# One pass over the second norm, indexer and rotation becomes one pass per batch, with the second batch's rotation inside the attention units

### What does this kernel compute?

```python
x = x + attn_a(layernorm(x))          # linear attention, no softmax
x = x + ffn(layernorm(x))             # 8 experts, top-1 routing, W1 and W2
x = x + attn_b(layernorm(x))          # below
x = x + ffn(layernorm(x))             # the same experts' weights again

def attn_b(x):                        # x: 2 batches x 1024 tokens x 128; 16 heads of 8; 4 indexer heads of 32
    q_I, k_I = x @ W_Iq.T, x @ W_Ik.T
    gate = sigmoid(q_I . k_I + gate_bias)              # per batch and indexer head, 1024 x 1024
    sel = the 32 largest gates of each row (first 4 keys always in), causal
    q, k = rotary(x @ W_q.T), rotary(x @ W_k.T)        # x*cos + swapped*sin
    v = (x @ W_v.T) * sigmoid(x @ W_gv.T)
    o = softmax(q k / sqrt(8), where sel) @ v
    return (o * sigmoid(x @ W_go.T)) @ W_o.T
```

### What does the change do?

The stretch before the units is done for batch one first. Its indexer rows are copied by DMA from one place of SBUF to another, and the first two or three units' logits, exponentials and keys are made between the rotations. ScalarE evicts the rotation products of batch two unchanged; GpSimd rotates and splits them in 38 steps spread over the first 14 units. The zeroing of the stacked operands goes from ScalarE after the experts to GpSimd at the start. Gated values go from VectorE to GpSimd, with one more copy by ScalarE. The searches' buffers (KEY, EXPK, PROB) lie where the experts' weights were; these are loaded a second time behind the units. Inside the units, banks 0 to 3 are handed out in turn, and logits are made in slot 6 and not in slot 1 of the eight.

```diff
+def spread_banks():
+    fills = []
...
+    held, since = [None] * 4, [-4, -3, -2, -1]
+    bank_of, held_by = {}, {}
+    for k, what in enumerate(fills):
+        n = 2 if what[0] == "logits" else 1
+        b = min(range(5 - n), key=lambda b: max(since[b:b + n]))
+        bank_of[what] = b
+        held_by[what] = [o for o in dict.fromkeys(held[b:b + n]) if o]
+        held[b:b + n], since[b:b + n] = [what] * n, [k] * n
+    return bank_of, held_by
...
-PARTS = 6
+PARTS = 4
...
+LATE = [(i, part) for i in range(NR, 2 * NR) for part in range(7 if ROPES[i][0] == 0 else 12)]
+LATE_STEPS = 14
...
-        EXPK = [arena[:, 1024 * i:1024 * (i + 1)] for i in range(2)]
-        KEY = [arena[:, 2048 + 1024 * i:2048 + 1024 * (i + 1)] for i in range(3)]
-        PROB = [arena[:, 5120 + 512 * i:5120 + 512 * (i + 1)] for i in range(4)]
+        KEY = [W1f[:, 1024 * i:1024 * (i + 1)] for i in range(3)]
+        EXPK = [W2f[:, 1024 * i:1024 * (i + 1)] for i in range(2)]
+        PROB = [W2f[:, 2048 + 512 * i:2048 + 512 * (i + 1)] for i in range(4)]
...
         def stage_indexer(sp, n):
-            s = n % 2
-            for o, dst in ((0, IQ[s]), (1, IK[s])):
+            s, b, hi = n % 2, n // IDX_HEADS, n % IDX_HEADS
+            for o, dst in ((0, IQ), (1, IK)):
+                src = big[D_IDX * hi:D_IDX * (hi + 1), o, b * SEQ:(b + 1) * SEQ]
...
+            for i in range(NR):
+                store_stacks(i)
+            sp.wait_ge(consts_set, 3)
+            stacks_stored(0)
+            stage_heads(sp, 0)
+            stage_heads(sp, 1)
+            sp.wait_ge(v_ready, QT)
+            stage_values(sp, 0)
+            stage_values(sp, 1)
...
+                if n == 2:
+                    for i in range(NR, 2 * NR):
+                        store_stacks(i)
+
+            sp.wait_ge(bias_ready, NU)
+            sp.dma_start(W1s[:, :, :], W1.rearrange("e p f -> p e f")).then_inc(experts_loaded, 16)
+            sp.wait_ge(pv_step, KB_BASE[NU] * HPI)
+            sp.dma_start(W2s[:, :, :, :], W2.rearrange("e (c p) d -> p e c d", p=P)).then_inc(experts_loaded, 16)
...
+            third_part(0)
+            third_part(1)
+            key(0)
+            third_part(2)
+            key(1)
+            third_part(3)
+            for t in range(TILES):
+                gated_value(t)
+
+            for j in range(NU + LAG_MAX):
                 if 0 <= j - LAG_BIAS < NU:
                     bias(j - LAG_BIAS)
+                for n in share(range(len(LATE)), LATE_STEPS, j):
+                    late_rope(n)
+                if 0 <= j - LAG_MAX < NU:
+                    max_parts(j - LAG_MAX)
                 if j + AHEAD < NU:
                     key(j + AHEAD)
-                if 0 <= j - LAG_MAX < NU:
-                    max_parts(j - LAG_MAX)
...
-            for s in range(2):
-                act.copy(QSw[s], zero[:, 0:1].to_broadcast([P, 2048])).then_inc(zero_rows_set, 1)
-                act.copy(KS[s].rearrange("p a n -> p (a n)"), zero[:, 0:1].to_broadcast([P, 2048])).then_inc(zero_rows_set, 1)
...
+            deviations(2, 3)
+            transposed(2, 3)
+            first_part(2)
+            second_part(1)
+            early_expk(0)
+            early_expk(1)
+            first_part(3)
+            second_part(2)
+            second_part(3)
+            for t in range(TILES):
+                gates(t)
...
+            early_expk(2)
+            indexer_rows(2)
+            indexer_rows(3)
+            for i in range(NR, 2 * NR):
+                evict_rope(i)
...
+            rotate(0)
+            rotate(1)
+            rest(0)
+            experts_back(0, 3)
+            rotate(2)
+            rest(1)
+            rotate(3)
+            rest(2)
+            rest(3)
...
-                    if r == 1 and j + AHEAD < NU:
+                    if r == 6 and AHEAD0 <= j + AHEAD < NU:
                         indexer(j + AHEAD)
```

More of the change, by code:

```diff
@@ L89 @@
 AHEAD = 2
+AHEAD0 = AHEAD + 1
 LAG_BIAS, LAG_MAX, LAG_ROWS, LAG_PV, LAG_OUT = 1, 2, 3, 4, 5
@@ L97, in share @@
     return items[len(items) * r // slots:len(items) * (r + 1) // slots] if 0 <= r < slots else []
+def spread_banks():
+    fills = []
+    for j in range(NU + LAG_MAX):
+        m = j - LAG_MAX
+        n = MX_BASE[m + 1] - MX_BASE[m] if 0 <= m < NU else 0
+        for r in range(SLOTS8):
+            for i in share(range(n), 6, r):
+                fills += [("step", MX_BASE[m])] if i == 0 else []
+                fills += [("first", MX_BASE[m] + i)] + ([("step", MX_BASE[m] + i + 1)] if i + 1 < n else [])
+            if r == 6 and AHEAD0 <= j + AHEAD < NU:
+                fills += [("logits", j + AHEAD)]
+    held, since = [None] * 4, [-4, -3, -2, -1]
[7 more added lines that the diff above has]
+    return bank_of, held_by
+BANK_OF, HELD_BY = spread_banks()
 _first = -(-CAP // P)
@@ L124, in __init__, with add @@
         self.index, self.engine, self.nth, self.count = {}, [], [], {"act": 0, "dve": 0}
-    def add(self, key, engine):
+    def add(self, key, engine, reads=1):
         self.index[key] = len(self.engine)
         self.engine.append(engine)
-        self.count[engine] += 1
+        self.count[engine] += reads
         self.nth.append(self.count[engine])
@@ L226, in hybrid_block @@
         OALL = XNT[:, :].rearrange("p (n t c) -> p n t c", n=PAIRS, t=QT)
-        GO = big[:, 0, :].rearrange("p (t d) -> p t d", d=D)
-        SG = [sb(f"SG{i}", [P, D]) for i in range(2)]
+        GO = XN
+        SG = [arena[:, 9216 + 128 * i:9216 + 128 * (i + 1)] for i in range(4)]
+        VR = [(G, M)[i // 2][:, i % 2, :] for i in range(4)]
+        RAW = ([YT[0][:, :], YT[1][:, :], W1f[:, 3072:3584], W1f[:, 3584:4096]]
+               + [arena[:, 7168 + 512 * i:7168 + 512 * (i + 1)] for i in range(4)])
         rcos = arena[:, 0:1024]
@@ L241, in hybrid_block @@
         GAIN = [sb(f"GAIN{i}", [P, 512]) for i in range(2)]
-        larger = sb("larger", [P, 512], BF16)
+        larger = [sb(f"larger{i}", [P, 512], BF16) for i in range(2)]
         dsum = [sb(f"dsum{i}", [P, 4, 64]) for i in range(2)]
@@ L293, in hybrid_block @@
         sg_ready, v_ready = sem("sg_ready"), sem("v_ready")
-        zero_rows_set, stack_ready = sem("zero_rows_set"), sem("stack_ready")
         staged_idx = [sem(f"staged_idx{s}") for s in range(2)]
-        staged_qkv = [sem(f"staged_qkv{s}") for s in range(2)]
+        staged_qk = [sem(f"staged_qk{s}") for s in range(2)]
+        staged_v = [sem(f"staged_v{s}") for s in range(2)]
         ld_ready, expk_ready, key_ready, top_step, bias_ready = (
@@ L362, in hybrid_block, with plan_idx, plan_rope, plan_early_logits @@
         plan_ffn(0)
-        plan_xt(2)
-        for c in range(GROUPS):
+        def plan_idx(c):
             for o in range(2):
                 bk.add(("idx", o, c), "act")
[L367 to L372, removed]
+        def plan_rope(i, engine):
+            bk.add(("rope", i), engine)
+            bk.add(("ropesw", i), engine)
+        def plan_early_logits(j):
+            for half in range(2):
+                bk.add(("early", j, half), "act")
+            assert bk.index["early", j, 0] % 8 < 7
+        bk.add(("xT", 2, 0), "act")
+        bk.add(("xT", 2, 1), "act")
+        plan_idx(0)
+        plan_idx(1)
+        bk.add(("xT", 2, 2), "act")
+        plan_rope(0, "dve")
+        plan_rope(1, "dve")
+        bk.add(("xT", 2, 3), "act")
+        plan_rope(2, "dve")
+        plan_early_logits(0)
+        plan_early_logits(1)
+        plan_rope(3, "dve")
+        for t in range(TILES):
+            bk.add(("vg", t), "act", 3)
+        plan_early_logits(2)
+        plan_idx(2)
+        plan_idx(3)
+        for i in range(NR, 2 * NR):
+            plan_rope(i, "act")
         freed_before_units = {e: bk.count[e] for e in ("act", "dve")}
@@ L501, in _, with store_stacks @@
             sp.dma_start(rsin, rope_sin).then_inc(rope_loaded, 16)
[L503 to L508, removed]
+            sp.wait_ge(idx_ready, 2 * QT // 4)
             stage_indexer(sp, 0)
-            for i, (o, c) in enumerate(ROPES):
+            stage_indexer(sp, 1)
+            def store_stacks(i):
+                o, c = ROPES[i]
                 t0 = (c % 2) * 512
@@ L592, in _ @@
                 step(pool.memset(mh[i][:, :, :], 0.0))
+                step(pool.memset(KD[i][:, :, :], 0.0))
+            settle()
+            pool.sem_inc(consts_set, 1)
+            pool.wait_ge(slots_zeroed, 48)
+            step(pool.memset(arena[:, 9856 + SLOTS // P * D:16000], 0.0))
+            settle()
+            for i in range(2):
+                for r in (0, 64):
+                    step(pool.memset(KS[i][r:r + M_ROWS, :, :], -1.0))
             settle()
@@ L613, in _, with third_part @@
             move_tokens(0)
-            for i in range(len(ROPES)):
+            def third_part(i):
+                o, c = ROPES[i]
                 pool.wait_ge(part1_ready, i + 1)
@@ new lines, in late_rope @@
+            def late_rope(n):
```

(173 more changed lines are left out.)

222 lines of the change are left out of this document (99 added, 123 removed).

### What did one profiled run look like?

How to read it: one execution, slowest core, us unless ns; L and a number is a source line. 1 busy time by engine, 2 the same in 40 slices (tenths; PEclk the granted TensorE clock), 3 DMA queues, 4 the chain that set the end, 5 groups by cost and what they waited for, 6 DMA issues and landing times.

```text
span 941.4 us, 17543 instructions
## 1 busy us (share of the span) xinstructions
PE 681.2 (72%) x5739; PEld 371.9 (40%) x5818; DVE 669.0 (71%) x1962; ACT 502.7 (53%) x1017; POOL 360.5 (38%) x698
## 2 busy tenths in 40 slices
PE   5952692485288889789788787888888888543970
PEld 5741471241033344344344343344343344531640
DVE  4466221466888998998998998998989983682311
ACT  4345137464156667577577576676666666361330
POOL 3006004213545445445544544544544540034005
PEclk9965797597589999999899899999998999655995
DMA  8500212066600040030030040030120000002113
GB/s 265 201 1 37 74 36 87 20 229 181 157 1 1 2 72 2 1 73 2 1 73 1 2 73 1 8 67 1 40 34 2 2 1 2 1 12 76 37 38 88
DMA packets 43585, 47.11 MB, mean 50 GB/s; under 512 B 4532, under 2 KB 35108, under 8 KB 43364
## 3 DMA queue, kind: packets, MB, share of 16 engines
q1 hardware_dynamic: 41444, 41.75, 17.4%
q0 software_dynamic: 2048, 4.20, 1.4%
HBM read 25.78 MB, written 18.84 MB: 47 GB/s over the span
## 4 chain that ended last, share of the span: by engine, by line
DVE 37%; PE 26%; issue 10%; ACT 5%; POOL 3%; DMA 1%; SPq 1%; POOLq 0%; DVEq 0%; ACTq 0%
PE PS L977 23%; DVE arena L1582 15%; DVE top L1580 9%; DVE larger L1593 7%; POOL XN L609 1%; ACT GAIN L923 1%; POOL XS L603 1%; PE PS L1008 1%; ACT arena L865 1%; DVE XN L1361 1%; PE PS L1287 1%; DVE rden L1604 1%; DVE stats L1348 0%; DVE XNT L1607 0%; DMA stacks<-arena 0%
## 5 line engine op out<-in xcount | busy, mean ns | idle before, releaser
L915 ACT ACTIVATE arena<-PS 128x512 f32<-128x512 f32 x288 | 169.2, 596 | 83.8 <-PE PS L977 80.5
L1580 DVE MAX8 top<-arena 128x8 f32<-128x1024 f32 (+7 forms) x256 | 194.5, 760 | 17.6 <-POOLq L648 8.3
L977 PE MATMUL PS<-arena 128*128 128x256 bf16 (+7 forms) x896 | 188.5, 293 | 9.6 <-issue 5.3
L1582 DVE MATCH_REPLACE8 arena<-top,arena 128x1024 f32<-128x1024 f32 (+7 forms) x256 | 190.1, 742 | 0.0
L1593 DVE CUSTOM_DVE_ANT_0 larger<-PS,GAIN 128x512 bf16<-128x512 f32 (+7 forms) x256 | 109.6, 452 | 34.9 <-PE PS L977 27.2
L923 ACT ACTIVATE GAIN<-PS 128x512 f32<-128x512 f32 (+4 forms) x176 | 91.2, 518 | 58.4 <-PE PS L977 56.3
L977 PE MATMUL PS<-arena,VA 128*9 128x128 f32 x2304 | 110.9, 280 | 5.5 <-ACT arena L915 5.1
L977 PEld LDWEIGHTS PS<-arena 128*128 128x128 bf16 (+1 forms) x896 | 89.4, 115 | 47.4 <-issue 7.1
L977 PE MATMUL PS<-BIAS,ident_b 128*128 128x512 bf16 (+7 forms) x256 | 68.8, 300 | 30.5 <-DVE mx L1593 30.4
L977 PE MATMUL PS<-ident_b,BIAS 128*128 128x512 bf16 x210 | 82.9, 395 | 1.0 <-ACT arena L937 0.7
L603 POOL DMA_INDIRECT XS<-XN,pos x32 | 36.1, 1127 | 122.6 <-DVE pos L1436 114.6
(11 more groups left out here) (172 smaller groups left out, 1169.6 us busy)
## 6 DMA issues: line engine op xcount, KB each, us to landing
arena<-stacks SPq DMA_DIRECT2D x32, 192.0 KB
big<-idx_by_pair SPq DMA_DIRECT2D x32, 128.0 KB, 2.8
stacks<-arena SPq DMA_DIRECT2D x8, 384.0 KB, 2.7
XS<-arena SPq DMA_DIRECT2D x1, 2112.0 KB, 18.6
W1s<-in_L_ffn_W_dram SPq DMA_DIRECT2D x1, 2048.0 KB, 9.0
idx_by_pair<-big SPq DMA_DIRECT2D x4, 512.0 KB, 3.1
stacks<-arena SPq DMA_DIRECT2D x8, 256.0 KB, 3.0
arena<-XS SPq DMA_DIRECT2D x14, 128.0 KB, 2.3
```

The source lines that it names most:

```text
L915: act.activation(PROB[n % 4], PS[:, 4 + n % 2, :], ACT.Exp, scale=HD ** -0.5).then_inc(prob_ready, 1)
L977: return pe.matmul(out_, lhsT, rhs, start=start, stop=stop, skip_group_check=True)
L1580: dve.max(top8[:, :], kv).then_inc(top_step, 1)
L1582: dve.match_replace(kv, top8[:, :], kv, TAKEN).then_inc(top_step, 1)
```

### How fast was the old version?

| | us |
|---|---|
| time, median of 3 runs (942.58 to 943.36) | 942.92 |
| the profiled execution's own time | 943.12 |
| span of the profile | 941.4 |
| VectorE busy, whole span | 669.0 |
| TensorE busy, whole span | 681.2 |
| GpSimd busy, whole span | 360.5 |
| VectorE / TensorE / ScalarE / GpSimd busy in 300 to 500 us | 185.83 / 170.26 / 131.35 / 100.77 |
| VectorE / TensorE / ScalarE / GpSimd busy in 200 to 225 us | 18.27 / 16.16 / 14.73 / 6.32 |
| VectorE / TensorE / ScalarE / GpSimd busy in 225 to 240 us | 6.59 / 5.94 / 6.86 / 8.88 |

### What was predicted before the run?

The prediction took a serial stretch before the units and VectorE inside them (busy 185.8 us of 200) as bounds: 942.9 - 37 (earlier searches) + 3 (late steps) - 9 (bank rotation) = 900 us, range 882 to 917.

### Did it help?

The kernel now needs 4.7% less time.

The changed kernel takes 898.75 us (median of 4 runs, 897.71 to 899.93) against 943.14 us of the kernel before in the same session: ratio 0.9527, 95% interval 0.951 to 0.9544. The profiled execution took 898.24 us, its span is 896.5 us.

What follows compares the result with a forecast made beforehand.

Steps and rivals of the forecast that it cites:

- the lead at the fourth search: Start of the units: searches start 42 us earlier, 5 us is given back, which leaves 37 us.
- The head start: Before the units: the first search waits only for batch one and starts near 196 us, not 238.31, 42 us earlier.
- the arrival of the gathered tokens: Before the units: first group added at 158.45 us, last gather issued at 171.36 us; neither was to move much.
- the removal of ScalarE's zeroing: Before the units: zeroing that holds the first normalisation 7.84 us goes, so groups 0 to 2 are normalised between gathers.
- The give-back: First searches: GpSimd's gated values and first late steps put the third key near 219 us, wanted at 214; 5 us lost.
- The late steps inside the units: First 14 units: GpSimd gains some 33 us of work, short units could wait for a key; 3 us lost.
- The way to a slower kernel: In 14 units: keys queue behind GpSimd's late steps, VectorE idles some 3 us in each; 948 us, slower given 0.03.
- The rotation of banks: Inside the units: rotating four banks attacks VectorE's wait for TensorE, 9.1 us in 200; up to 23 us, 9 counted.
- Loading the experts' weights again: Behind the units: the second load runs under routing, at no cost.

### Why was the prediction right in the whole and wrong in two of its steps?

The forecast was 900 us, 882 to 917, faster. The measured time is 898.75. The range and the direction held, but that the sum came so close is luck: the lead at the fourth search is 27.10 us where 37 were forecast, 9.9 too few, and the units behind it win 16.38 us where 6 were forecast (9 less 3), 10.4 too many.

**Main cause.** The change wins 44.4 us, and two things make it. First, the searches no longer wait for batch two's work. With the units' banks and logits put back as they were, the kernel still took 919.5 us against 944.43, a gain of 24.9; that figure holds everything else in the change, the search buffers and the gated values too, which no run took apart. With all of batch two's rotation put ahead of the third key it took 933.72, and the third search waited 39.17 us for that key. Second, the rotation of the banks together with the logits in slot 6 of a unit's eight takes the kernel from 919.5 to 898.75 us, 20.8 us (the sessions differ by 1.3 us, which is why the two gains add up to more than 44.4). Neither of these two won anything alone: slot 6 with fixed banks took 931.29 us, and the rotation in slot 1, tried in the kernel before, made that 6.3 us slower.

**The head start was forecast at 42 us and is 33.65.** The step that failed is that the arrival of the gathered tokens would not move. The gathers start at 156.30 us and not at 152.12. Four memsets of GpSimd, 7.46 us together, stand beside VectorE's normalisations before the experts, which take 2.77 and 3.66 us for four and not 1.12: 4.19 us more. With the memsets moved behind the scatters they took 1.12 again, the first search started at 200.31 us, and the kernel took 892.87 us, 5.9 less; that this is more than 4.19 is not accounted for. The Trainium skill, "SBUF — State Buffer", section "Who interferes with whom", says that VectorE's `tensor_scalar` in a two-port mode and a GpSimd instruction lock each other out for a whole instruction, whichever issues first. The 2.77 and 3.66 us agree with that, but no row tells the mode. The forecast read the removal of ScalarE's zeroing as pure gain and never priced the work where it went. With the zeroing back on ScalarE the first search started at 204.66 us, the same as with it on GpSimd.

Also on the way to the first search are 3.48 us in which VectorE waits for the third group's standard deviation behind ScalarE's indexer copies, and subtractions beside GpSimd's first keys and third parts: 1.25 and 1.37 us where the same shape takes 0.42 undisturbed. The kernel before has one such of 1.38 us too, so not all of this is new. The same section of the Trainium skill says that a VectorE instruction with two SBUF inputs contends with a GpSimd one that reads SBUF; the 1.37 us agree with that. No run took the wait or these subtractions away alone.

**The give-back was forecast at 5 us and is 6.55.** The forecast was that the third key comes late; it does, and the third search waits 3.23 us for it. In front of that key GpSimd stands 4.78 us idle for ScalarE's copy of batch two's rotation product and then does two late steps. The wait of 4.00 us of the first row maximum for TensorE was not in the sum.

**The late steps inside the units were forecast to cost 3 us and cost about 2.** These are the 38 steps of batch two's rotation that GpSimd does over 14 units; together they are 38.5 us long and not 33. With all of them ahead of the third key, the sixty units from the fourth to the last search took 485.30 us, against 487.67 with the steps spread. With fixed banks and the logits in slot 1 the spread steps cost nothing that shows: 99.62 us from the fourth to the sixteenth search against 99.47 in the kernel before. The way to a slower kernel that the forecast named, 3 us in each of 14 units, did not happen.

**The rotation of banks was forecast at 9 us, and the units win 16.4, or 18.8 without the late steps.** The step that failed is that rotation by itself attacks VectorE's wait for TensorE. Alone it lengthened that wait from 9.1 us in 200 to 11.1 and cost 6.3 us; with fixed banks and slot 6 the wait was 11.4 us, and with both it is 6.2. The forecast did not count the logits' slot at all. It also priced only the wait. Over the sixty units that wait fell from 22.9 to 13.7 us, by 9.2, which is the size forecast; but VectorE's busy time fell by 5.5 us more for the same work. In the rows, instructions that follow without a wait overlap a little (a row maximum of 0.69 us starts at 231.94 us and the next instruction at 232.56), so each wait that goes may give back some overlap too; that is a reading of the rows, and no run tested it.

Why rotation and slot need each other is argued, not shown. In slot 1 the logits take two of the four banks in the midst of the `first` and `step` products; by slot 6 these are done. That fits the waits of the exponential in slot 1 (12.0 us with the rotation, 4.4 without), but no run changed the number of banks or the choice among them in slot 1. Why slot 6 costs 14.4 us where the banks are fixed, and the logits have their own two in either slot, stays open: VectorE there waits 11.4 us in 200 for `first` and 2.4 for the values' products, against 9.5 and none with slot 1, and what holds TensorE back was not traced.

**Loading the experts' weights again was forecast to be free, and is.** From the last MAX8, at 775.47 us before and 730.28 after, to the end of the span it is 165.9 us before and 166.2 after.

### What carries over to other kernels?

Work moved to an idle engine must be priced at its new place too: see what runs beside it there, not only what it frees. A scheme that hands out buffers in turn and the order in which they are asked for are one change, so try all four combinations before crediting or dropping either. Work for a later batch can ride behind a bottleneck almost for nothing if it comes in small pieces; the same work in one piece ahead of the first key gave most of the head start away.

### What did the runs show of the hardware?

Four memsets of 2 partitions by 2048 bf16 took GpSimd 7.46 us, while one of 128 partitions by 1920 f32 took 1.70 us and one of 128 by 4224 f32 took 3.62 us. So 2 partitions were no cheaper than 128 at this length per partition. ScalarE showed the same on its side in the kernel before: an operation on 2 partitions by 2048 took 1.91 us and a copy of 128 partitions by 2048 took 1.90 us.

TensorE's granted clock differed between two executions of the same code in the same stretch: from 172 to 185 us it was 0.90 of full speed in the changed kernel and 0.65 in the one with fixed banks and slot 1, which differs only in the units. From 160 to 172 us both stood at 0.50, the lower level of 1.2 GHz, with TensorE busy 1.73 and 1.11 us of 12. The first search came 3.16 us later in the second.
